# Projections as steps of the two 16-head attentions' plans, in blocks shared with them

## The diff under test

The load block and the first projection join the block of the first attention, and the normalisation and second projection join that of the second attention. The projections become steps X of the plans. In the first plan the queries and keys of tokens 0 to 511 are projected, picked and padded, and their maxima stand in front of the transposes and projections of tokens 512 to 1023; the values come last. The padding of the second half of the first keys goes from VectorE to ScalarE, and the copy of the first layer's values from VectorE to ScalarE (its zero bias is dropped). Zeroing of qp and kc goes from VectorE to GpSimd, and the copy of XT's first half is shared by VectorE and ScalarE. The weights are loaded ahead of the second half of x. In the second attention the plan's order becomes keys, then queries; the table of the exponential is loaded before the last copy of XT.

The diff, cut to its core (removed loading and projection functions are seen in the kernel above):

```diff
+    def part(self):
+        K, hb, t = self.K, self.hb, self.t
+        ph = Phase(self.nc, "load")
+        mask = hb.ctc[:, 0:P]
+        self.s_id, self.s_w, self.s_m, self.s_pick, self.s_round, self.s_zero, self.s_clear, self.s_small = (ph.sem(x) for x in (
+            "identity", "weights", "mask", "pick", "rounded_constants", "zeros", "mask_cleared", "constants"))
         self.s_x = [ph.sem(f"x{n}") for n in range(NB)]
...
+        self.s_t, self.s_xt, self.s_mask, self.s_ones, self.s_qz, self.s_kz = (ph.sem(x) for x in (
+            "transposed", "transposes_out", "mask_made", "values_cleared", "queries_cleared", "keys_cleared"))
         small = [(hb.onerow[:], t["onerow"]), (hb.rows[:], t["rows"]), (hb.sums[:], t["sums"]), (hb.pack[:], t["pack"])]
...
+        self.constants = 16 * len(small)
+        block = yield ph
+
+        @block.sync
+        def _(sp):
+            xv = t["x"].rearrange("(c p) d -> p c d", p=P)
+            sp.dma_start(hb.X[:, 0:CB, :], xv[:, 0:CB, :]).then_inc(self.s_x[0], 16)
+            sp.dma_start(K.ident[:], t["ident"]).then_inc(self.s_id, 16)
+            for dst, src in [(hb.hw[0][:], t["hw0"]), (hb.hb[0][:], t["hb0"])]:
+                sp.dma_start(dst, src).then_inc(self.s_w, 16)
+            sp.dma_start(hb.X[:, CB:, :], xv[:, CB:, :]).then_inc(self.s_x[1], 16)
+            sp.dma_start(mask, t["mask"]).then_inc(self.s_m, 16)
+            for dst, src in small:
+                sp.dma_start(dst, src).then_inc(self.s_small, 16)
+
+        @block.gpsimd
+        def _(pool):
+            pool.dma_start(hb.pick[:], t["pick"]).then_inc(self.s_pick, 16)
+            for dst, name in ((K.identr, "ident"), (hb.sel, "sel")):
+                pool.dma_start(dst[:], t[name]).then_inc(self.s_round, 16)
+            pool.memset(hb.qp[MROW:, :, :].bitcast(F32), 0.0).then_inc(self.s_qz, 1)
+            pool.wait_ge(self.s_m, 16)
+            pool.wait_ge(self.s_clear, 1)
+            pool.wait_ge(self.s_qz, 1)
+            pool.tensor_copy(K.maskq[:, BANK - P:], mask).then_inc(self.s_mask, 1)
+            pool.wait_ge(self.s_mask, 1)
+            pool.memset(hb.v[:], 0.0).then_inc(self.s_zero, 1)
+            pool.wait_ge(self.s_zero, 1)
+            pool.memset(hb.v[:].rearrange("p c g (j r) -> p (c g j) r", r=32)[:, :, ONE:ONE + 1], 1.0).then_inc(self.s_ones, 1)
+            pool.wait_ge(self.s_ones, 1)
+            for i, kc in enumerate(hb.kc):
+                pool.memset(kc[MROW:, :].bitcast(F32), 0.0).then_inc(self.s_kz, 1)
+                pool.wait_ge(self.s_kz, i + 1)
+
+        @block.scalar
+        def _(act):
+
+            act.wait_ge(self.s_clear, 1)
+            act.activation(K.table[:, 0:1], K.maskq[:, 0:1], ACT.Exp)
+            act.wait_ge(self.s_t, 2)
+            act.activation(hb.XT[:, BANK // 2:BANK], K.bank(7)[:, 0:BANK // 2], ACT.Copy).then_inc(self.s_xt, 1)
+            act.wait_ge(self.s_w, 32)
+
+        @block.vector
+        def _(dve):
+            dve.memset(K.maskq[:], 0.0).then_inc(self.s_clear, 1)
+            dve.memset(hb.mz[:].bitcast(F32), 0.0)
+            dve.memset(hb.rr[:].bitcast(F32), 0.0)
+            dve.wait_ge(self.s_t, 1)
+            dve.tensor_copy(hb.XT[:, 0:BANK // 2], K.bank(6)[:, 0:BANK // 2]).then_inc(self.s_xt, 1)
+            dve.wait_ge(self.s_w, 32)
+
+        @block.tensor
+        def _(pe):
+            pe.wait_ge(self.s_clear, 1)
+            K.keep_warm(pe, LOAD_WARM[0], BANK - P)
+            pe.wait_ge(self.s_id, 16)
+            self.transposes(pe, 0)
+            K.keep_warm(pe, LOAD_WARM[1], BANK - P, 3)
+            pe.wait_ge(self.s_w, 32)
...
+    def transposes(self, pe, n):
+        pe.wait_ge(self.s_x[n], 16)
+        if n:
+            pe.wait_ge(self.s_xt, 2)
+        for c in range(CB):
+            last = pe.transpose(self.K.bank(6 + c // 2)[:, P * (c % 2):P * (c % 2) + P], self.hb.X[:, CB * n + c, :], self.K.ident[:])
+            if c % 2:
+                last.then_inc(self.s_t, 1)
+
+    def second_half(self, act):
+        act.wait_ge(self.s_t, 4)
+        act.activation(self.hb.XT[:, BANK:].rearrange("p (b k) -> p b k", b=2), self.K.psum[:, 6:8, 0:BANK // 2], ACT.Copy)\
+           .then_inc(self.s_xt, 1)
+
+    def wait_tokens(self, pe, kind, half):
+        pe.wait_ge(self.s_xt, half + 2)
+
+LOAD_WARM = 10, 2
...
+class Projection:
+    def __init__(self, K, hb, layer, queries, units, numbers):
+        self.K, self.hb, self.layer, self.queries, self.units, self.numbers = K, hb, layer, queries, units, numbers
+        self.ahead = 0
+
+        self.rounded = [sum(kind < 2 for kind, _, _ in units[:n + 1]) for n in range(len(units))]
+        self.load = None
+
+    def begin(self, ph):
+        self.banks = Banks(ph, [self.K.bank(i) for i in self.numbers], "projected")
+        self.places = [self.banks.place(sum(kind < 3 for kind, _, _ in self.units[:n])) for n in range(len(self.units))]
+        self.s_hi = ph.sem("hi_made")
...
+    def tensor(self, pe, n):
+        (kind, a, cols), hb = self.units[n], self.hb
+        if kind == 3:
+            return self.load.transposes(pe, 1)
+        w, weights = self.banks.claim(pe, self.places[n]), hb.hw[self.layer]
+        self.wait_tokens(pe, kind, a // BANK)
...
+    def scalar(self, act, n):
+        (kind, a, cols), hb = self.units[n], self.hb
         if kind < 2:
-            w = banks.filled(act, banks.place(n))
+            w = self.banks.filled(act, self.places[n])
...
+                           bias=hb.hb[self.layer][:, kind:kind + 1]).then_inc(self.s_hi, 1)
+        elif kind == 3:
+            self.load.second_half(act)
+        elif self.layer == 0:
+            w = self.banks.filled(act, self.places[n])
+            act.wait_ge(self.load.s_ones, 1)
+            act.activation(self.values(a), w.rearrange("p (c h r) -> p c h r", c=CB, r=HD), ACT.Copy)\
+               .then_inc(self.banks.free[self.places[n][0]], 1)
+
+    def vector(self, dve, n):
+        (kind, a, cols), hb = self.units[n], self.hb
+        if kind == 3 or kind == 2 and self.layer == 0:
+            return
+        w = self.banks.filled(dve, self.places[n])
...
@@ -542,6 +555,9 @@
     @block.gpsimd
     def _(pool):
         zero = pool.to_reg(0.0)
+        if not load:
+            pool.memset(hb.qp[MROW:, :, 0:nq].bitcast(F32), 0.0).then_inc(s_qz, 1)
+            pool.wait_ge(s_qz, 1)
         for s in steps:
...
@@ -572,7 +588,11 @@
     def _(act):
         for s in steps:
             kind, n, i = s
-            if kind == "keys" and not n and (not i or not first):
+            if kind == "project" and n >= proj.ahead:
+                proj.scalar(act, n)
+            if kind == "keys" and not n:
+                if load and not i:
+                    act.wait_ge(load.s_small, load.constants)
                 w, at = banks.filled(act, work[s]), keys_no[n, i]
...
@@ -620,13 +640,8 @@
     def _(dve):
         for s in steps:
             kind, n, i = s
-            if kind == "keys" and not n and i and first:
-                w, at = banks.filled(dve, work[s]), keys_no[n, i]
-                for j in range(HG):
-                    dve.tensor_scalar(kpad[:, n, j, BANK * i:BANK * i + BANK], w, hb.rows[:, j:j + 1],
-                                      hb.onerow[:, j:j + 1], ALU.mult, ALU.add).then_inc(s_kd[at], 1)
-                dve.wait_ge(s_kd[at], HG)
-                dve.sem_inc(banks.free[work[s][0]], 1)
+            if kind == "project" and n >= proj.ahead:
+                proj.vector(dve, n)
...
@@ -680,6 +697,16 @@
         pairs = 0
         for s in steps:
             kind, n, i = s
+            if s in work and not work[s][1]:
+                proj.leave(pe, work[s][0])
+            if kind == "project" and n >= proj.ahead:
+                proj.tensor(pe, n)
+            if kind in ("keys", "queries") and not n:
+                if load and not i:
+                    pe.wait_ge(load.s_mask, 1)
+                    K.fill(pe, HEAD_WARM[kind == "queries"], banks.claim(pe, work[s]))
+                    pe.wait_ge(load.s_pick, 16)
+                proj.done(pe, int(kind == "queries"), i)
             if kind == "keys" and not n:
                 w, a = banks.claim(pe, work[s]), slice(BANK * i, BANK * i + BANK)
...
@@ -708,8 +737,11 @@
                 c, x, j, heads = job.maxima[i]
                 w, keys = banks.claim(pe, work[s]), job.keys(c, x)
                 if n + i == 0:
-                    K.keep_warm(pe, 14 if first else 5)
-                elif n == 0 and not first:
+                    if load:
+                        K.fill(pe, HEAD_WARM[2], w)
+                    pe.wait_ge(load.s_qz if load else s_qz, 1)
+                    K.keep_warm(pe, 0 if load else 5)
+                elif n == 0 and not load:
                     K.keep_warm(pe, 1)
...
@@ -738,6 +772,8 @@
             if kind == "weigh":
                 job, c = jobs[n], i
                 a = job.first(c)
```

(136 more changed lines are left out.)

4 lines of the change are left out of this document (3 added, 1 removed).

## What the kernel has to compute

```python
def _L0_attn_ref(x, Wq, Wk, Wv, Wo, bo):           # H = 16 heads of 8, n = 1024, causal
    q, k, v = split_heads(x @ Wq), split_heads(x @ Wk), split_heads(x @ Wv)
    scores = jnp.einsum('bhqd,bhkd->bhqk', q, k)
    scores = jnp.where(causal, scores, -jnp.inf)
    attn = jax.nn.softmax(scores / np.sqrt(HD).astype(np.float32), axis=-1)
    ctx = jnp.einsum('bhqk,bhkd->bhqd', attn, v).transpose(0, 2, 1, 3).reshape(b, n, D)
    return ctx @ Wo + bo
...
def _forward(hs, ...):                             # 16 heads of 4 (KPH), all 1024 keys, not causal
    Q, K, V = hs @ q_w + q_b, hs @ k_w + k_b, hs @ v_w + v_b
    attn = jax.nn.softmax(jnp.einsum('bhsk,bhtk->bhst', Q[..., :KPH], K) / math.sqrt(KPH), axis=-1)
    mla_out = ao @ o_w + o_b                       # ao is attn @ V, padded to 128
    ...
    return hs + 0.3 * moe_out
...
x = _layernorm(x + _L0_attn_ref(...))
x = _layernorm(x + _L0_ffn_ref(...))
x = _layernorm(x + _L1_attn_ref(...))
x = _layernorm(x + _L1_ffn_ref(...))
```

## Baseline

| what | value |
|---|---|
| time, median of 3 runs | 402.19 us (401.8 to 402.31) |
| profiled execution, its own time | 401.93 us |
| span of its slowest core (core 1) | 400.1 us |
| spans of the 8 cores | 396.6 to 400.1 us |
| mean granted clock of the cores | 0.959 to 0.988 |
| TensorE busy | 363.0 us (91%) |
| VectorE busy | 262.4 us (66%) |
| ScalarE busy | 224.9 us (56%) |
| GpSimd busy | 117.3 us (29%) |

### One profiled run, no edit

One profiled execution on the slowest core, in us unless ns is written; L12 is line 12 of the kernel. 1 busy time (PEld: TensorE's weight loads), 2 busy tenths in 40 slices (PEclk: granted clock), 3 DMA queues, 4 the chain that ended last, 5 costly groups with the idle time before them and its releaser, 6 DMA issues. The chain is left out here.

```text
span 400.1 us, 7629 instructions; the slowest of 8 cores (396.6 to 400.1 us)
## 1 busy us (share of the span) xinstructions
PE 363.0 (91%) x2623; PEld 242.0 (60%) x2623; DVE 262.4 (66%) x730; ACT 224.9 (56%) x446; POOL 117.3 (29%) x182
## 2 busy tenths in 40 slices
PE   4889999999999997878999997797999999998992
PEld 2554565656565664463577664675476776575992
DVE  7489999988777711367997701654569885435434
ACT  1233285878697883365477884547175644307453
POOL 6003461812112343406650002305002856300000
PEclk9798999999999999599999999999899999998997
DMA  6060221000000000004207100993535000000000
GB/s 139 1 158 2 58 59 16 11 1 4 8 10 4 9 8 11 0 0 101 49 2 184 38 5 13 312 278 82 138 101 107 2 1 2 2 2 0 2 1 13
DMA packets 25718, 19.33 MB, mean 48 GB/s; under 512 B 11600, under 2 KB 23088, under 8 KB 25552
## 3 DMA queue, kind: packets, MB, share of 16 engines
q1 hardware_dynamic: 25248, 18.45, 18.5%
q0 software_dynamic: 432, 0.39, 0.4%
HBM read 11.09 MB, written 1.18 MB: 31 GB/s over the span
## 5 line engine op out<-in xcount | busy, mean ns | idle before, releaser
L597 ACT ACTIVATE attn_pr<-psum 128x512 f32<-128x512 f32 (+1 forms) x216 | 110.0, 593 | 39.5 <-PE psum L735 38.7
L658 DVE TENSOR_REDUCE attn_mx<-psum 128x1 f32<-128x512 f32 x128 | 79.0, 685 | 10.1 <-PE psum L723 9.5
L723 PE MATMUL psum<-kpad,qp 128*128 128x512 f32 (+3 forms) x256 | 82.5, 391 | 2.1 <-DVE mz L654 0.8
L735 PE MATMUL psum<-qp,kpad 128*128 128x256 f32 (+3 forms) x320 | 78.4, 334 | 0.1
L735 PEld LDWEIGHTS psum<-qp,kpad 128*128 128x128 f32 x320 | 51.7, 189 | 23.4 <-ACT attn_pr L597 12.2
L654 DVE CUSTOM_DVE_ANT_0 psum<-psum,maskq_sb 128x128 f32<-128x128 f32 (+3 forms) x128 | 58.5, 532 | 9.6 <-PE psum L723 9.1
L723 PEld LDWEIGHTS psum<-kpad,qp 128*128 128x128 f32 x256 | 45.3, 192 | 19.3 <-issue 5.1
L748 PE MATMUL psum<-attn_pr,v 128*32 128x256 f32 (+3 forms) x640 | 54.5, 449 | 0.0
L554 POOL TENSOR_SCALAR kpad<-kc,rows_sb,onerow_sb 128x512 fp32r<-128x512 f32 x48 | 36.3, 780 | 50.5 <-PE psum L703 35.8
L561 POOL TENSOR_SCALAR_AFFINE_SELECT attn_pr<-attn_pr 128x512 f32<-128x512 f32 x32 | 20.3, 637 | 69.0 <-ACT attn_pr L597 69.0
L1475 ACT ACTIVATE attn_p<-psum 128x512 f32<-128x512 f32 (+3 forms) x48 | 22.5, 490 | 24.0 <-PE psum L1593 23.4
(11 more groups left out here) (205 smaller groups left out, 546.8 us busy)
## 6 DMA issues: line engine op xcount, KB each, us to landing
ex_w<-in_w SPq DMA_DIRECT2D x44, 128.0 KB, 3.4
kc<-khi SPq DMA_DIRECT2D x12, 128.0 KB, 2.4
attn_qa<-attn_qa SPq DMA_DIRECT2D x4, 256.0 KB, 3.3
attn_kb<-attn_ka SPq DMA_DIRECT2D x2, 512.0 KB, 5.0
attn_values<-attn_vs SPq DMA_DIRECT2D x2, 512.0 KB
ex_w<-attn_values SPq DMA_DIRECT2D x2, 512.0 KB, 4.8
kc<-klo SPq DMA_DIRECT2D x6, 128.0 KB, 2.3
qp<-qhi SPq DMA_DIRECT2D x6, 128.0 KB, 2.4
```

The lines of the kernel that those rows point to most:

```text
L597: act.activation(pr[chunk_no[n, c] % RING][:, j:j + heads, a:a + w], tiles[at % TILES][:, 0:heads * w].rearrange("p (j q) -> p j q", q=w), ...
L658: last_read = dve.reduce_max(dst, w[:, 0:heads * keys].rearrange("p (j k) -> p j k", j=heads), AX.X, negate=True)
L723: last = pe.matmul(w[:, keys * h:keys * h + keys], qp[:, job.g, q:q + P], kpad[:, job.g, j + h, BANK * x:BANK * x + keys], start=True, sto ...
L735: last = pe.matmul(tiles[at % TILES][:, job.at(c, h)], kpad[:, job.g, j + h, P * c:P * c + P], qp[:, job.g, job.q0 + a:job.q0 + job.qw], s ...
```

## Measured

Change in run time: -0.77%.

The changed kernel took 399.84 us (median of 20 runs, as many of the kernel before beside them), a ratio of 0.9923 with a 95% interval of 0.9904 to 0.9942. That is 3.1 us less (0.0077 of 402.2), where 10 us less was forecast. The profiled execution took 401.41 us, a slower one than the median, so its stages are more use than its total. The spans of its cores are 394.4 to 399.7 us, those of before 396.6 to 400.1.

What follows compares the result with a forecast made beforehand. A serial chain bounds the kernel until the first maxima, then full VectorE, later TensorE. 12.3 us earlier, less 1.5 and 1.5 given back, gains 9.3; 402.2 - 9.3 - 0.7 = 392.2 us, range 388.5 to 396.8.

Steps and rivals of the forecast that it cites:

- The serial start: Before the first attention's first maxima: the chain ends near 11.8 us, so these maxima come 12.3 us earlier.
- The weights: At the kernel's start: last piece issued by about 2.4 us, landing in 4.2, so projecting starts near 6.6.
- The projections: Ahead of the first maxima: two units at 0.94 us each, four 512-column matmuls having taken 3.75 us before.
- The paddings: Just ahead of the first maxima: only the first padding, 0.69 us, counted in the chain (2.76 for four).
- What is given back: Among the first attention's maxima: two remainders on VectorE, 1.5 us, and waits for the second half's chain, estimated at 1.5.
- A full VectorE carries an early start to the end: Behind the first maxima: VectorE, then TensorE, is full, so the first attention's gain of 9.3 us reaches the end.
- The second attention: First maxima hardly move, as queries are copied behind four paddings; maxima then find all heads ready, worth about 0.7 us.
- The low clock as the way to a slower kernel: First two jobs' maxima: short steps leave TensorE at half clock, 12 us back, 404 us; chance of slower 0.05.

## Looking back

### Why the prediction had the direction right and the size wrong

**The main cause of the gain.** The changed kernel took 0.9923 (0.9904 to 0.9942) of the time before because the maxima of tokens 0 to 511 start ahead of the projection of tokens 512 to 1023, so that this projection and what hangs on it no longer delay VectorE's work. With that placement alone undone, and the shared block, the order of loads and all moved work kept, the ratio was 1.0000 (0.9975 to 1.0025). That holds for the time, which is the slowest core's. On the mean of the eight cores the kernel with the placement undone still had spans 1.2 us shorter than before (397.2 us against 398.4), on the slowest core hardly any (399.9 against 400.0). In its trace the slower cores are those on which the two projections of tokens 512 to 1023 ran at the low clock, in 3.7 us instead of the 1.9 of before, with all maxima behind them. How much of the placement's worth is that, and how much the order itself, was not separated. The first maxima matmul came at 17.3 us in the mean of the cores instead of 23.9, so 6.6 us earlier; 4.2 us of it are still there at the first attention's last maxima (137.8 us against 142.0).

**The serial start, predicted at 11.8 us, measured at 17.86 on the slowest core: the steps that failed.** Three terms of the sum were too small, and they add up to the 6.0 us that were missing. With the 1.0 us of the second attention below they are most of the 6.9 us between the 10 us forecast and the 3.1 measured.

- The weights. Projecting was to begin near 6.6 us, from a landing time of 4.2 us for the biases. It began at 8.88: the landing took 6.3 us, since the change also issues GpSimd's 384 KB of constants at 1.3 us instead of 4.55 us. With those issues put behind a 3.5 us memset, and nothing else changed, the landing took 4.1 us and the ratio was 0.9874 (0.9851 to 0.9897). This is 2.3 us. The Trainium skill (DMA: Bandwidth & Descriptors, section "Issuing engines are not separate DMA queues") says that transfers started by different engines run on the same 16 DMA engines and interleave. These two landings agree, with 4.1 us against 6.3.
- The projections. "Two units at 0.94 us" read a row of four matmuls in 3.75 us as four units. One 512-column projection in float32 is one matmul call and leaves two matmul records here (1.91 us for the two at 19.18 us), so the row was two units. Two units took 3.51 us at a granted clock of 0.56, not 1.88: 1.6 us missed. At full clock they take 1.98 us, which six of eight cores got with the constants loaded late.
- The paddings. Only the first of four (0.69 us) was counted, but the first tile of maxima holds 128 keys of all four heads and waits for all four: 2.79 us, and the row of before showed it, with the paddings ending at 23.83 (21.07 + 2.76) and the matmul at 24.13. This is 2.1 us. With the constants late and two of the four paddings on VectorE besides, the first maxima came 1.0 us earlier, and the ratio went from 0.9874 to 0.9831 (0.9792 to 0.9870); these two intervals overlap.

**What is given back while the second half is projected among the maxima, predicted at 3.0 us, measured at 2.3 in the mean of the cores and 2.6 on the slowest: nearly right.** From the first maxima to the first unmasked one the cores took 10.25 us in the unrounded mean instead of 7.93. On the slowest core two remainders of 0.75 us, as forecast, and one wait of 0.96 us, where 1.5 was estimated, make 2.5 of it. The wait has a cause that was not named: the second half's picked keys sit in one of the four banks that the maxima use, until ScalarE has made its four paddings, 2.78 us.

**A full VectorE carries an early start to the end: right.** In the changed kernel, the same with the constants late, and that with the paddings shared too, the first maxima came at 17.3, 14.7 and 13.7 us, the last maxima at 137.8, 135.4 and 134.3, and the ratios were 0.9923, 0.9874 and 0.9831. So nearly all of what is won before the first maxima is kept (3.6 us there, 3.5 at the last maxima).

**The second attention, predicted 0.7 us faster, was 0.3 us slower: failed.** From the normalisation to the last weighing it took 78.2 us at best instead of 77.9. That queries copied behind four paddings would keep the first maxima about where they were was right in kind, but the table load ahead of XT's last copy was not put into the sum. The first maxima came 18.7 us behind the block's start instead of 18.1. With the second attention left in its old form the copy came 0.8 us earlier and the first maxima came at 18.4, yet the whole part took 78.3 us. So the table load and the new order cost 0.3 us ahead of the first maxima and win 0.3 to 0.4 behind them, where 0.7 was forecast; the other 0.3 us are lost in the normalisation, joined or not: GpSimd's first step comes 0.14 us later there, and VectorE's step on the variances takes 0.35 us instead of 0.18. Why is open. On four of the eight cores this part took 79.7 to 79.9 us, with a stretch at the low clock in it: on two of them 8 to 12 us behind the block's start, on the other two some 30 us behind it. The granted clock from 168 to 171 us, core 0 (no such stretch) and then core 7 of the changed kernel:

```profile
168.00:171.00 3.00, 2.44 (x18) 2.02 (x18) 2.34 (x5) 2.50 (x5) 0.00 (x0) 1.00 0.00 0
```

```profile
168.00:171.00 3.00, 2.35 (x13) 2.35 (x14) 2.01 (x13) 2.17 (x6) 0.00 (x0) 0.67 0.00 0
```

Such a stretch fell on 8 of the 32 cores in the four profiled kernels with the joined second block, and on none of the 16 in the two without it. Whether the joined block brings it on is open. The timed ratio with only the first attention's half of the change, 0.9945 (0.9914 to 0.9976), doesn't separate the second half's worth from zero.

**The low clock as the way to a slower kernel (TensorE at half clock through the first maxima): did not happen in that size.** From 18.0 to 28.4 us the granted clock was 0.84, against 0.82 in the same stretch of work before.

**Left open.** Between the last maxima of the first attention and the normalisation the profiled change lost 1.4 us (21.5 us in the mean instead of 20.1). On its slowest core VectorE waited there 3.80 us for a transfer (ctc<-attn_ct) to land, where before it waited 2.37. Such a wait of 3.35 to 3.80 us fell on six cores of the changed kernel's trace and on four in each of the two with the constants late; on all 24 cores of the kernel before, the one with the first half alone and the one with the placement undone it was 2.2 to 2.4. The kernel with the first half alone has the same instructions up to there, so these alone don't bring it on; one execution of each kernel can't say more. It is part of why the profiled execution, at 401.41 us, shows less gain than the 399.84 us of the median.

### What to carry to other kernels

Here a serial start ended in an engine that stayed full, and what was cut ahead of that engine's first tile was nearly all kept (3.5 us of 3.6). In such a case sum the chain from what the first tile waits for (here all four paddings), and count matmul calls and their records separately. Loads that were moved earlier in one queue delayed what another queue loaded at that time (6.3 us against 4.1), so after such a move take the old landing times as doubtful. Joining the blocks without the new order gave no gain in the timed ratio here (1.0000); the reordering that it made possible did. And where the slowest core is timed, what stands on the serial path is paid at the low clock of the unluckiest core.

### What was not expected of the hardware

A 1 KB load took 6.3 us to land with 384 KB of other constants issued beside it, and 4.1 with those issued 3 us later. The eight cores, with one program, had their first maxima up to 4.1 us apart when the low clock fell on different work (19.0 to 23.1 us with the placement undone); two 512-column projections took 1.98 us at full clock (granted 1.00) on some cores and 3.78 us at the low one (0.50) on others.
